# Causal attention and a small feed-forward layer on eight cores: the last sequence's first block of queries is attended last

## The chip, the cores and the metric

The kernel runs on the 8 cores of one Trainium2 chip (trn2). Each core gets 4 of the 32 sequences, and no core talks to another. The metric is the device time in microseconds (us) of the slowest core, lower is better.

A core has these engines: TensorE (PE in the profile, with its weight loads as PEld), VectorE (DVE), ScalarE (ACT), GpSimd (POOL) and SyncE (SP), whose queue issues nearly all transfers of this kernel in the order in which they stand.

## The reference

```python
x = x + attention(layernorm(x))         # x: 32 sequences x 2048 tokens x 1024, f32
x = x + ffn(layernorm(x))

# attention, 16 heads of 64
qkv = encodings @ attn_w.T + attn_b     # split per head into q, k, v
mask = arange(n)[:, None] <= arange(n)[None, :]          # key <= query
scores = where(mask, einsum('bhki,bhqi->bhkq', k, q) / 8, -10000.0)
probs = softmax(scores, axis=2)         # over the keys
out = einsum('bhkq,bhkl->bhql', probs, v) @ out_w.T + out_b

# feed-forward: 1024 -> 64 features, each through its own 16 hidden units, -> 1024
s = x @ Win + bin_
g = einsum('btmh,mh->btm', relu(s[..., None] * W1 + b1), W2) + b2
out = g @ Wout + bout
```

## The kernel before

A sequence is cut into 4 blocks of 512 tokens. A **stage** is one such block: stages 0 to 3 are sequence 0, and so on to 15. Within its sequence a stage has a group, `i % 4`, and since the mask is causal a block of group g is attended over 4(g + 1) tiles of 128 keys: group 0 has little attention, a fourth block (group 3) has most.

For stage i the steps are, by the names in the code:

- `LX`, `LS`, `LR`, `LN`, `T1` (with 0 as their second number): load rows, first layer norm (statistics and the normalising itself on VectorE, the root on ScalarE), transposing DMA into the single buffer `s_xlnT`.
- `QK` u k: one chain of 8 matmuls for a pair of heads u, queries (k = 0) or keys (k = 1), 16 chains. `V` t r: values, 8 chains. Results leave PSUM over VectorE (sometimes ScalarE), and `IN` spreads them by DMA into `s_qx` and `s_k`.
- `S`: scores of a burst of slots (1024 columns of PSUM each, at most 3), `E`: exponential of a slot on ScalarE into `s_probs`, with the triangle masks on GpSimd, `A`: product with the values, then VectorE divides by the sum (`s_rc`, `s_combn`), and `CT` transposes by DMA into `s_ct`.
- `OP`: output projection, 8 chains, added on VectorE to the rows in `s_xr`, which `LXR` loaded once more and to which GpSimd added the bias (`XB`). Then the second layer norm and its transpose (`LS`, `LR`, `LN` with 1, `T2`), and the feed-forward part: `SC` (a chain), `RE` (8 on ScalarE), `FA` (8 on VectorE), `FD`, `FG`, `WO` (8 single matmuls) and `ST`, the store. For the last two stages a chain `FC` on TensorE stands for `FA`, `FD` and `FG`.

So a stage has 272 matmuls that are not attention. They fill TensorE between the bursts of attention. What fills attention of stage i is set out in `stage(i)`: the second half of V(i), QK(i, 7), then `out_projection` and `ffn` of stage i - 1, then most of QK and V of stage i + 1. V and QK of i + 1 can't start before `T1` of i + 1, and `T1` waits for the last chains that read `s_xlnT` for stage i.

The order is made ahead of the run by `Plan`, a list scheduler in the program with its own costs. Its `attend` walks over the bursts. For each block it computes a pace, the work to be filled in over the ScalarE time of the block, and lets `fill` put in chains until that pace is met:

```python
att = [self.cost(m) for m in mine]
total = sum(x[2] * x[3] for x in self.work) + sum(c[0] for c in att)
pace = total / sum(c[1] for c in att)
```

The last stage, 15, is a fourth block. It is attended in two halves of 256 queries (blocks 15 and 16 of `blocks(nst)`), so that the output projection of its first two tiles can stand in its second half. Its last two tiles, and what follows them, stand behind all attention. Nothing of a stage 16 is there to fill it.

## Time and profile before

| | |
|---|---|
| time, median of 3 runs | 1795.86 us (1795.42 to 1800.53) |
| the profiled execution | 1791.34 us |
| span of its slowest core (core 3) | 1789.8 us |
| spans of the 8 cores | 1773.7 to 1789.8 us |
| mean granted TensorE clock of core 3 | 0.976 |
| TensorE matmul busy | 1653.0 us, 92% of the span |
| ScalarE busy | 1193.5 us, 67% |
| VectorE busy | 1000.8 us, 56% |
| GpSimd busy | 504.4 us, 28% |

The shares are means over stages of different kinds. A stage is found in the trace by VectorE's division behind each head's product (line 1090): 16 of them end a block. Matmuls overlap in the pipeline, so that a busy time of TensorE counts the tail of the last matmul of each run too.

### The profile page before, as it was taken

What the parts mean: (1) busy time and instruction counts of PE and PEld (TensorE: products, weight loads), DVE (VectorE), ACT (ScalarE), POOL (GpSimd) and SP (SyncE); (2) the same over time, 40 slices, a digit from 0 to 9 for tenths busy, and PEclk for the clock granted to TensorE, in tenths of its full rate; (3) what the DMA queues carried; (4) which work ended last, traced back from release to release, by engine and by line L of the source; (5) the groups of instructions that cost most, each with busy time, mean ns of one, the idle gap of its engine ahead of it and who ended that gap; (6) DMA issues with size and microseconds to landing.
All of it is one profiled execution on the core that took longest, in us unless ns stands there. A gap on an engine that the chain in (4) does not pass through costs nothing.

```text
span 1789.8 us, 41542 instructions; the slowest of 8 cores (1773.7 to 1789.8 us)
## 1 busy us (share of the span) xinstructions
PE 1653.0 (92%) x15922; PEld 790.1 (44%) x15922; DVE 1000.8 (56%) x1962; ACT 1193.5 (67%) x1537; POOL 504.4 (28%) x665
## 2 busy tenths in 40 slices
PE   5789999999999899999999899999899999999875
PEld 2334444444444344444444344444444444445442
DVE  3455846464476757536457675736437774644322
ACT  1225678799726467889854476889963566877893
POOL 1333231311422341321331423131142324251120
PEclk9889999999999999999999999999999999999897
DMA  8794543541445444433433636334325544351211
GB/s 160 161 142 127 166 85 85 130 99 40 131 109 149 127 138 114 130 63 87 124 84 95 172 84 165 89 116 113 95 69 129 154 107 140 68 154 31 91 44 39
DMA packets 329749, 197.10 MB, mean 110 GB/s; under 512 B 285583, under 2 KB 301967, under 8 KB 329552
## 3 DMA queue, kind: packets, MB, share of 16 engines
q1 hardware_dynamic: 323808, 185.43, 40.0%
q0 software_dynamic: 4656, 8.92, 3.5%
q8 instruction: 128, 2.10, 0.5%
q14 instruction: 69, 0.57, 0.1%
q10 hardware_dynamic: 1088, 0.09, 0.0%
HBM read 85.03 MB, written 33.55 MB: 66 GB/s over the span
## 4 chain that ended last, share of the span: by engine, by line
PE 67%; ACT 8%; DVE 8%; DMA 7%; issue 6%; SPq 3%; POOL 1%; DVEq 0%; ACTq 0%; POOLq 0%
PE psF L920 28%; PE psS L920 13%; PE psS L950 13%; PE psO L974 12%; ACT s_probs L1191 5%; ACT s_ct L1213 2%; DVE s_xr L1137 2%; DVE s_xln L1124 2%; DVE s_st L1105 2%; SPq L895 2%; DMA s_xlnT<-s_xln 1%; DMA s_k<-s_kst 1%; DMA s_ct<-s_xln 1%; DMA s_xr<-x 1%; POOL s_probs L1268 1%
## 5 line engine op out<-in xcount | busy, mean ns | idle before, releaser
L1191 ACT ACTIVATE s_probs<-psS 128x1024 bf16<-128x1024 f32 (+2 forms) x1248 | 1069.1, 918 | 480.0 <-PE psS L950 446.9
L1268 POOL TENSOR_TENSOR s_probs<-s_probs,s_tril 128x256 bf16<-128x256 bf16 x512 | 348.1, 698 | 1159.1 <-ACT s_probs L1191 1158.3
L974 PEld LDWEIGHTS psO<-s_v,s_probs 128*128 128x128 bf16 x8704 | 323.6, 98 | 177.2 <-issue 110.3
L974 PE MATMUL psO<-s_v,s_probs 128*128 128x65 bf16 x8704 | 374.7, 195 | 13.0 <-DVE s_combn L1094 8.8
L950 PE MATMUL psS<-s_q,s_k 64*128 64x512 bf16 (+2 forms) x1392 | 354.7, 339 | 30.5 <-ACT s_probs L1191 15.2
L950 PE MATMUL psS<-s_qx,s_k 64*128 64x512 bf16 (+3 forms) x1392 | 354.5, 339 | 18.1 <-ACT s_probs L1191 16.5
L920 PE MATMUL psF<-s_xlnT,s_wqk 128*128 128x512 bf16 x1176 | 291.4, 380 | 0.6 <-issue 0.3
L920 PE MATMUL psF<-s_ow,s_ct 128*128 128x512 bf16 x680 | 174.8, 389 | 8.7 <-DVE s_xr L1137 5.6
L920 PE MATMUL psS<-s_xlnT,s_wqk 128*128 128x512 bf16 x744 | 179.8, 380 | 2.6 <-ACT s_probs L1191 2.0
L950 PEld LDWEIGHTS psS<-s_q,s_k 64*128 64x128 bf16 x1392 | 100.1, 94 | 161.8 <-issue 83.1
L920 PE MATMUL psF<-s_wv,s_xlnT 128*128 128x512 bf16 x624 | 157.3, 383 | 11.3 <-DVE s_v L1069 5.3
L950 PEld LDWEIGHTS psS<-s_qx,s_k 64*128 64x128 bf16 x1392 | 99.0, 94 | 131.5 <-ACT s_probs L1191 59.4
L1276 POOL TENSOR_TENSOR s_xr<-s_xr,s_ob 128x512 f32<-128x512 f32 x124 | 141.0, 1163 | 49.5 <-DMA s_xr<-x 49.5
L920 PEld LDWEIGHTS psF<-s_xlnT,s_wqk 128*128 128x128 bf16 x1176 | 100.9, 98 | 109.1 <-issue 12.6
L1137 DVE TENSOR_TENSOR s_xr<-psF,s_xr 128x512 f32<-128x512 f32 x137 | 93.0, 679 | 60.6 <-PE psF L920 48.0
L1090 DVE RECIPROCAL s_rc<-psO 128x4 f32<-128x4 f32 (+1 forms) x272 | 47.8, 176 | 136.3 <-PE psO L974 135.5
L1094 DVE TENSOR_TENSOR s_combn<-psO,s_rc 128x256 bf16<-128x256 f32 (+1 forms) x272 | 111.2, 409 | 10.5 <-DMA s_ct<-s_combn 1.2
L1060 DVE TENSOR_SCALAR s_kst<-psF,s_bqk 128x512 bf16<-128x512 f32 x70 | 52.4, 749 | 115.2 <-PE psF L920 115.1
L1069 DVE CAST s_v<-psF 128x512 bf16<-128x512 f32 x81 | 55.9, 690 | 102.1 <-PE psF L920 101.7
L1213 ACT ACTIVATE s_ct<-s_xln,s_b,s_w 128x512 bf16<-128x512 f32 (+1 forms) x136 | 101.4, 804 | 9.1 <-DVE s_xln L1143 9.1
L1060 DVE TENSOR_SCALAR s_q<-psF,s_bqk 128x512 bf16<-128x512 f32 x79 | 58.8, 744 | 86.6 <-PE psF L920 86.4
L920 PEld LDWEIGHTS psS<-s_xlnT,s_wqk 128*128 128x128 bf16 x744 | 66.9, 98 | 80.9 <-issue 10.1
(86 smaller groups left out, 1234.3 us busy)
## 6 DMA issues: line engine op xcount, KB each, us to landing
s_xl<-x SPq DMA_DIRECT2D x64, 512.0 KB, 4.4
s_xr<-x SPq DMA_DIRECT2D x64, 512.0 KB, 5.7
out<-s_xr SPq DMA_DIRECT2D x62, 512.0 KB, 3.4
s_qx<-s_q SPq DMA_DIRECT2D x256, 64.0 KB, 2.0
s_k<-s_kst SPq DMA_DIRECT2D x512, 32.0 KB, 1.9
s_wqk<-wqk_p POOLq DMA_DIRECT2D x8, 512.0 KB, 8.1
s_ct<-s_combn SPq DMA_TRANSPOSE x136, 2.3
s_wv<-wv_r POOLq DMA_DIRECT2D x4, 512.0 KB, 8.7
```

The costliest lines, as they stand in the source:

```text
L920: mm = e.matmul(psF[f][0:rows, 0:mv.shape[-1]], lhs(c), mv, start=c == 0, stop=c == 7, skip_group_check=True)
L950: mm = e.matmul(psS[:, o:o + nq], s_k[lo:lo + 64, ko:ko + 128], q[lo:lo + 64, u * QB + q0:u * QB + q0 + nq], start=True, stop=True, skip_g ...
L974: mm = e.matmul(psO[:, k * 65:(k + 1) * 65], P[:, o:o + 128], s_v[:, (kt * NH + at.h) * 65:(kt * NH + at.h + 1) * 65], start=opening, stop ...
L1060: w.on(e.tensor_scalar(dst, psF[f], bias, None, ALU.add), *filled(key)).then_inc(free[f], 1)
L1069: w.on(e.tensor_copy(dst, src), *filled(key)).then_inc(free[f], 1)
L1090: w.on(e.reciprocal(rc, ov[:, :, 64:65]), attended, task_end[a]).then_inc(recipd, 1)
L1094: w.on(e.tensor_tensor(dst, ov[:, :, 0:64], rc.broadcast_to([128, nt, 64]), ALU.mult), recipd, head + 1).then_inc(normed, 1)
L1137: w.on(e.tensor_tensor(xr, psF[bank[key]], xr, ALU.add), *filled(key)).then_inc(free[bank[key]], 1)
L1191: w.on(e.activation(s_probs[k % PB][:, c0:c1], psS[:, o + c0:o + c1], AF.Exp, bias=0.0, scale=0.125), scored, k + 1).then_inc(expd, 1)
L1213: e.activation(s_ct[i % 2][:, a * QB + tk.start:a * QB + tk.stop], s_s[i][:, tk], AF.Relu, bias=s_b1[:, a:a + 1], scale=s_w1[:, a:a + 1]). ...
L1268: made = w.on(e.tensor_tensor(dg, dg, tri, ALU.mult), expd, k + 1)
L1276: e.tensor_tensor(x, x, s_ob[:, c], ALU.add).then_inc(biased, 1)
```

## The change

There are now 17 stage numbers, 0 to 16 (`nst` is 17). The last sequence has stages 12 to 16:

- Stage 12 is its first block and makes keys and values only (`has_queries` is false for it). It has no attention, no output projection and no feed-forward part at its place.
- Stages 13, 14 and 15 are its second, third and fourth block, as before, but the fourth is attended whole.
- Stage 16 is its first block again: its rows are loaded, normalised and transposed a second time, it makes queries only (`has_keys` is false), and is attended last in two halves of 256 queries over the keys that stage 12 made. A burst of such a half takes two heads.

The rows of stage 16 for the residual go into `s_wv` and its normalised rows into `s_wqk`, since the weights there have no further use. `LXR` of stage 16 waits for the last V chain of stage 15, `LN` of stage 16 for its QK chains. `FC` is used for stage 16 alone: stages 14 and 15 have `FA`, `FD` and `FG` on VectorE like the others.

Between the attention of stage 11 and that of stage 13 stands `keys_alone`. The pace is changed too: `LATER` takes 8 us of work out of what is to be filled into blocks of group 1 and of group 2, and what is not filled stays for the next block; stage 14 leaves 10 us more. In the two halves at the end the pace is zero or less, so that chains are filled in only where TensorE would wait.

```diff
-    return [(i, 0, 4) for i in range(nst - 1)] + [(nst - 1, 0, 2), (nst - 1, 2, 2)]
+    return [(i, 0, 4) for i in range(nst - 1) if has_queries(i, nst)] + [(nst - 1, 0, 2), (nst - 1, 2, 2)]
...
+def has_queries(i, nst):
+
+    return i != nst - 5
...
+def has_keys(i, nst):
+
+    return i != nst - 1
...
     if nt < 4:
-        for h in range(NH):
-            sl = half_block(h, past, t0)
-            out += [sl[n:n + 2] for n in range(0, len(sl), 2)]
+        for h in range(0, NH, 2):
+            out.append(half_block(h, past, t0) + half_block(h + 1, past, t0))
         return out
...
+LATER = (0.0, 8.0, 8.0, 0.0)
+LATER_END = 10.0
+LATER_KEYS = 0.0
...
 def on_vector(i, nst):
 
-    return i < nst - 2 and i % NG in VECTOR
+    return i < nst - 1 and has_queries(i, nst) and i % NG in VECTOR
...
+    def keys_alone(self, i):
+
+        for t in range(4):
+            self.v(i, t, 1)
+        self.qk(i, 7)
+        for u in range(3):
+            self.qk(i + 1, u)
+        for t in range(4):
+            self.v(i + 1, t, 0)
+        for u in range(3, 7):
+            self.qk(i + 1, u)
+        self.out_projection(i - 1, i - 1, range(4))
+        self.ffn(i - 1, 0, range(4))
...
+                if bu.nt < 4:
+                    total = 0.0
+                total -= LATER[group(bu.i, nst)] + (LATER_END if bu.i == nst - 3 else 0.0) + \
+                    (LATER_KEYS if bu.i == nst - 7 else 0.0)
                 pace = total / sum(c[1] for c in att)
...
+            if alone:
+                self.keys_alone(bu.i + 1)
+                self.limit = 1e9
+                scores(n + 1)
+                self.limit = 0.0
...
-    nst = nseq * NG
+    nst = nseq * NG + 1
...
         def row(i, t):
-            return s_xl[t] if i == nst - 1 and t < 2 else s_xr[t]
+            return s_wv[:, t * 2048:(t + 1) * 2048].bitcast(F32) if i == nst - 1 else s_xr[t]
+
+        def normed_row(i, t):
+
+            return s_wqk[:, t * 1024:(t + 1) * 1024] if i == nst - 1 else s_xln[1][t % 2]
```

Where it moves instructions, first place: TensorE at the end of the attention of stage 11. Before, the scores of the first burst of stage 12 (L950) stand ahead of the last product of stage 11 (L974, x10), and a part of a chain follows it:

```order
L974 MATMUL psO<-s_v,s_probs 128x65 x24
L950 MATMUL psS<-s_q,s_k 128x512
L950 MATMUL psS<-s_qx,s_k 128x384
L950 MATMUL psS<-s_qx,s_k 128x256
L950 MATMUL psS<-s_q,s_k 128x128
L950 MATMUL psS<-s_q,s_k 128x256
L950 MATMUL psS<-s_qx,s_k 128x128
L950 MATMUL psS<-s_qx,s_k 128x512
L950 MATMUL psS<-s_q,s_k 128x384
L974 MATMUL psO<-s_v,s_probs 128x65 x10
L920 MATMUL psF<-s_wv,s_xlnT 128x512 x6
```

Of the changed kernel, from the last product of stage 11 (here L1050; L996 is the chains' line, `s_wv` the values, `s_wqk` queries and keys, `s_ow` the output projection):

```order
L1050 MATMUL psO<-s_v,s_probs 128x65 x10
L996 MATMUL psF<-s_wv,s_xlnT 128x512 x8
L996 MATMUL psS<-s_wv,s_xlnT 128x512 x8
L996 MATMUL psF<-s_wv,s_xlnT 128x512 x8
L996 MATMUL psS<-s_wv,s_xlnT 128x512 x8
L996 MATMUL psF<-s_xlnT,s_wqk 128x512 x8
L996 MATMUL psS<-s_ow,s_ct 128x512 x8
L996 MATMUL psF<-s_ow,s_ct 128x512 x8
L996 MATMUL psS<-s_ow,s_ct 128x512 x8
L996 MATMUL psF<-s_wv,s_xlnT 128x512 x8
L996 MATMUL psS<-s_ow,s_ct 128x512 x8
```

There are 145 such matmuls in one row, up to the first scores of stage 13; the longest such row before, outside the start of the program, has 58.

Second place: the end of the program on TensorE. Before, behind the last product:

```order
L974 MATMUL psO<-s_v,s_probs 128x65 x31
L920 MATMUL psF<-s_ow,s_ct 128x512 x8
L920 MATMUL psS<-s_ow,s_ct 128x512 x8
L920 MATMUL psF<-s_ow,s_ct 128x512 x8
L920 MATMUL psS<-s_ow,s_ct 128x512 x8
L920 MATMUL psF<-s_ct,s_win 128x256 x8
L920 MATMUL psF<-s_ct,s_fmat 128x256 x8
```

Of the changed kernel, behind the last product (L1107 is `WO`; those between the `s_ow` chains are of stage 15):

```order
L1050 MATMUL psO<-s_v,s_probs 128x65 x7
L996 MATMUL psF<-s_ow,s_ct 128x512 x8
L996 MATMUL psS<-s_ow,s_ct 128x512 x8
L996 MATMUL psF<-s_ow,s_ct 128x512 x8
L1107 MATMUL psS<-s_wout,s_g 128x512 x2
L1107 MATMUL psF<-s_wout,s_g 128x512
L1107 MATMUL psS<-s_wout,s_g 128x512 x2
L1107 MATMUL psF<-s_wout,s_g 128x512
L1107 MATMUL psS<-s_wout,s_g 128x512 x2
L996 MATMUL psF<-s_ow,s_ct 128x512 x8
L996 MATMUL psF<-s_ct,s_win 128x256 x8
L996 MATMUL psF<-s_ct,s_fmat 128x256 x8
```

Behind these stand the four `WO` of the first half, and then `SC`, `FC` and `WO` of the second half. So the output matmuls of one whole stage and the feed-forward part of a first half have come behind the last product.

Third place: VectorE behind its last division. Before, it has the four additions of the output projection (L1137), the statistics (L1105, L1108) and the normalising (L1124):

```order
L1094 TENSOR_TENSOR s_combn<-psO,s_rc 128x2x64
L1137 TENSOR_TENSOR s_xr<-psF,s_xr 128x512
L1137 TENSOR_TENSOR s_xr<-psS,s_xr 128x512
L1105 BN_STATS s_st<-s_xr 128x6 x2
L1108 BN_AGGR s_mv<-s_st 128x2
L1137 TENSOR_TENSOR s_xr<-psF,s_xr 128x512
L1137 TENSOR_TENSOR s_xr<-psS,s_xr 128x512
L1105 BN_STATS s_st<-s_xr 128x6 x2
L1108 BN_AGGR s_mv<-s_st 128x2
L1124 TENSOR_SCALAR s_xln<-s_xr,s_mv,s_rs 128x512 x4
```

Of the changed kernel, from the same division (L1234 is `FA`, L1241 `FG`, L1181 and L1184 the statistics, L1204 the normalising, L1217 the additions, those into `s_xr` of stage 15):

```order
L1170 TENSOR_TENSOR s_combn<-psO,s_rc 128x2x64
L1234 SCALAR_TENSOR_TENSOR s_xln<-s_ct,s_w,s_xln 128x512 x6
L1181 BN_STATS s_st<-s_wv 128x6 x2
L1184 BN_AGGR s_mv<-s_st 128x2
L1217 TENSOR_TENSOR s_wv<-psF,s_wv 128x512
L1217 TENSOR_TENSOR s_wv<-psS,s_wv 128x512
L1241 SCALAR_TENSOR_TENSOR s_g<-s_xln,s_b 64x512
L1204 TENSOR_SCALAR s_wqk<-s_wv,s_mv,s_rs 128x512 x2
L1217 TENSOR_TENSOR s_wv<-psF,s_wv 128x512
L1217 TENSOR_TENSOR s_xr<-psS,s_xr 128x512 x2
L1217 TENSOR_TENSOR s_xr<-psF,s_xr 128x512
L1217 TENSOR_TENSOR s_xr<-psS,s_xr 128x512 x2
```

Three more additions into `s_xr`, two halves of a normalising, one addition into `s_wv` and then the two statistics of the last two tiles follow. What stood directly behind the last division has other work ahead of it now.

## Rows read from the trace of the kernel before

**Rows 1.** Busy time by stage of the program; each row is a stretch from:to, its length, then each engine.

```profile
core 3: us, PE busy (x) PEld busy (x) DVE busy (x) ACT busy (x) POOL busy (x), PEclk, DMA share, GB/s
347.50:479.80 132.30, 126.29 (x1460) 63.04 (x1459) 64.57 (x123) 118.21 (x145) 32.46 (x43) 1.00 0.35 90
...
969.20:1082.20 113.00, 104.88 (x865) 46.58 (x863) 80.14 (x149) 62.59 (x89) 31.27 (x40) 0.97 0.50 135
...
1193.70:1324.50 130.80, 125.96 (x1459) 63.02 (x1458) 63.71 (x122) 118.01 (x144) 30.48 (x40) 1.00 0.36 91
1324.50:1389.70 65.20, 61.80 (x447) 28.37 (x446) 44.28 (x93) 25.57 (x37) 21.39 (x32) 1.00 0.45 103
1389.70:1499.40 109.70, 102.15 (x865) 45.87 (x864) 79.69 (x149) 62.65 (x89) 31.31 (x40) 1.00 0.53 139
1499.40:1610.50 111.10, 109.54 (x1142) 53.76 (x1141) 55.95 (x107) 88.86 (x109) 44.30 (x52) 1.00 0.42 112
1610.50:1687.50 77.00, 69.30 (x793) 35.87 (x793) 31.15 (x73) 59.91 (x78) 10.98 (x16) 0.91 0.13 32
1687.50:1755.80 68.30, 54.39 (x798) 30.30 (x797) 20.00 (x57) 60.93 (x73) 15.36 (x20) 0.94 0.23 74
1755.80:1789.80 34.00, 15.49 (x52) 5.69 (x52) 11.22 (x22) 4.54 (x10) 0.00 (x0) 0.65 0.15 49
```

**Rows 2.** TensorE's waits from 1610.5 us to the end: total us, times, longest.

```profile
PE psS L950 <- ACT s_probs L1191: 15.6, 37, 1.4
PE psF L920 <- DMA s_ct<-s_xln: 9.8, 2, 8.6
...
PE psF L920 <- DMA s_ct<-s_combn: 3.0, 1, 3.0
```

**Rows 3.** TensorE in order of time: a run of projection matmuls in stage 12.

```profile
1361.03 7.07 PE L920 MATMUL psS<-s_xlnT,s_wqk 128*128 128x512 bf16 x32 [0.51 <-ACT s_probs L1191]
```

**Rows 4.** Matmuls of line 920 alone from 1389.7 to 1499.4 us.

```profile
1389.70:1499.40 109.70, 70.67 (x305) 27.23 (x304) 1.00 0.53 139
```

**Rows 5.** TensorE's waits from 1389.7 to 1499.4 us, one line.

```profile
PE psF L920 <- DVE s_xr L1137: 2.3, 1, 2.3
```

**Rows 6.** Exponentials of stage 12, then of 1610.5 to 1687.5 us: busy us, mean ns.

```profile
L1191 ACT ACTIVATE s_probs<-psS 128x896 bf16<-128x896 f32 x16 | 14.7, 917 | 31.2 <-PE psS L950 27.3 <-PE psO L974 3.8
L1191 ACT ACTIVATE s_probs<-psS 128x768 bf16<-128x768 f32 x8 | 6.4, 803 | 0.3 <-PE psO L974 0.3
...
L1191 ACT ACTIVATE s_probs<-psS 128x384 bf16<-128x384 f32 x16 | 7.8, 490 | 0.0
```

**Rows 7.** VectorE's groups from 1610.5 us to the end: busy us, mean ns.

```profile
L1094 DVE TENSOR_TENSOR s_combn<-psO,s_rc 128x128 bf16<-128x128 f32 x32 | 9.3, 291 | 1.1
L1137 DVE TENSOR_TENSOR s_xr<-psS,s_xr 128x512 f32<-128x512 f32 x13 | 8.8, 687 | 7.8 <-PE psS L920 6.9 <-PE psS L1031 0.8
L1105 DVE BATCH_NORM_STATS2 s_st<-s_xr 128x6 f32<-128x512 f32 x12 | 7.7, 680 | 0.0
...
L1124 DVE TENSOR_SCALAR s_xln<-s_xr,s_mv,s_rs 128x512 bf16<-128x512 f32 x12 | 6.4, 601 | 2.0 <-ACT s_rs L1208 2.0
L1090 DVE RECIPROCAL s_rc<-psO 128x2 f32<-128x2 f32 x32 | 5.4, 167 | 44.4 <-PE psO L974 44.3
```

**Rows 8.** VectorE's groups of the feed-forward part from 1324 to 1500 us.

```profile
L1154 DVE SCALAR_TENSOR_TENSOR s_xln<-s_ct,s_w,s_xln 128x512 f32<-128x512 bf16 x14 | 11.5, 821 | 0.5 <-ACT s_ct L1213 0.3
...
L1161 DVE SCALAR_TENSOR_TENSOR s_g<-s_xln,s_b 64x512 bf16<-64x512 f32 x2 | 1.7, 850 | 1.3 <-DMA s_xln<-s_xln 1.3
```

**Rows 9.** TensorE in order of time, the end of the program.

```profile
1755.15 0.56 PE L974 MATMUL psO<-s_v,s_probs 128*128 128x65 bf16 x7 [1.13 <-POOL s_probs L1268]
1758.74 3.45 PE L920 MATMUL psF<-s_ow,s_ct 128*128 128x512 bf16 x8 [3.03 <-DMA s_ct<-s_combn]
...
1775.93 1.86 PE L920 MATMUL psF<-s_ct,s_win 128*128 128x256 bf16 x8 [8.56 <-DMA s_ct<-s_xln]
```

**Rows 10.** VectorE in order of time, the last statistics.

```profile
1769.33 0.21 DVE L1108 BATCH_NORM_AGGREGATE s_mv<-s_st 128x2 f32<-128x12 f32 x1
```

207 lines of the change are left out of this document (118 added, 89 removed).

## The prediction, written before the changed kernel had run

> **What bounds the kernel now.** I read the stages first [rows 1], with TensorE's share in each. In a full stage TensorE is the bound: 125.96 of 130.8 us in stage 11 (a fourth block), 109.54 of 111.1 in stage 14, 61.8 of 65.2 in stage 12. ScalarE comes close in fourth blocks alone, 118.0 of 130.8 us. The last three stretches are different. From 1610.5 us TensorE has 139.2 of 179.3 us, and its granted clock means 0.91, 0.94 and 0.65. In the second half of the last fourth block (68.3 us) ScalarE is busy for 60.9 us, TensorE for 54.4. The waits of that stretch say why [rows 2]: 15.6 us in 37 waits for the exponentials, then 9.8 us for the transposes of the second layer norm and 3.0 us for that of the attention result. There is no next stage whose projections could fill the largest attention of the program, so ScalarE sets its time.
>
> **The price of a matmul that is not attention.** 32 in one run take 7.07 us from the first start to the last end [rows 3]. The last one's own latency is in that; a chain of 8 in a dense run starts 1.73 us after the one ahead (1.89 us alone, less 0.16 of tail), so one is 0.216 us.
>
> **The sum** follows the slowest core's span, 1789.8 us. The counts of matmuls come from TensorE's order before and now (a stage has 272).
>
> (a) Up to the start of stage 11's attention nothing is removed or added, but 40 matmuls fewer stand there now (3072 against 3112), as `LATER` hands them on. 1193.7 - 40 x 0.216 = 1185.1 us. Within each of sequences 0 to 2 `LATER` moves 32 to 40 matmuls, 7 to 9 us, from the second block into the fourth. TensorE bounds both (104.9 of 113.0 us, 126.3 of 132.3) [rows 1], so I cost the move at nothing. Cover that could be lost: the 4 to 8 us that TensorE idles in either. A gain is bounded by the idle of the fourth blocks, some 5 us each, of which better filling may remove a part; a loss by the same size in second blocks, where VectorE has 80.1 us of a stage that now shrinks from 113 to about 104. I take 0, with -4 to +9 for the three together.
>
> (b) From there to the last product of stage 15 the program has four blocks of attention: stages 11, 13, 14, 15. Their stretches before are 130.8, 109.7, 111.1, and for a whole fourth block 130.8 again: 482.4 us. They held 272 + 321 + 272 + 272 = 1137 matmuls (stage 13 by its own count, 305 chains' matmuls [rows 4] and 16 of `WO`). Now the order has 402 + 262 + 264 + 239 = 1167, since the keys and values of stage 12, 128 matmuls, are in there but its queries and its output projection aren't. 30 more are 6.5 us. In the last of them, 239 matmuls leave TensorE at about 126.0 - 33 x 0.216 = 118.9 us, level with ScalarE's 118.0. I therefore expect that block to lose its margin, at most 5 us, and count none of it, since its own 4.8 us of idle is already in the 130.8.
>
> A run of 145 matmuls now stands with no attention beside it. That costs no ScalarE time that is missed later. But `T1` of stage 13 can go only when V and QK 7 of stage 12 are through, and the attention that hid its four transposes is gone. Behind them lie all of stage 13's chains; what covers them is the output projection of stage 11, 8 chains or 13.8 us, and V as its tokens land. The nearest wait is that of TensorE for a transpose [rows 2]: 8.56 us in the worst case with nothing to cover it [rows 9]. Bounds are 0 and two such waits, 17. I take 4. Against it stands a wait that goes: TensorE waited 2.3 us in stage 13 for an addition of stage 12's output projection [rows 5], whose rows came late; that projection is now elsewhere. The last product of stage 15: 1185.1 + 482.4 + 6.5 + 4 - 2.3 = 1675.7 us.
>
> The second loading of the first block is new work: 4 transfers of 512 KB, 4 transposes on SP's queue, and on VectorE 4 statistics and 4 normalisings, 4 x (1.57 + 1.20) = 11 us [rows 7]. It falls in stage 15, where VectorE had 64 us of 131 in the fourth blocks before [rows 1] and TensorE's 118 us hide it; SP's other issues there are as before. The four `LXR` of stage 16 wait only for V chains long done, so they hold nothing behind them. I cost both at nothing; without the cover, if the transposes came late for the last queries, it would be up to 11 us, which (c) would show. `FC` becoming `FA`, `FD`, `FG` takes 8 matmuls from TensorE for stage 14, already in the counts, and gives VectorE some 6.5 us for it and as much for stage 15 [rows 8].
>
> (c) From there to the last product of stage 16. Work on TensorE: 105 matmuls (1 of stage 16's queries, 64 of `OP` 15, 8 of `SC` 15, 32 of `OP` 16), 22.7 us, and attention of group 0. Stage 12 has 61.8 us; 224 of its 447 matmuls are attention (160 products, 64 scores), so the 223 others took 48.2 us and attention 13.6. Sum 36.3 us. VectorE has 32 divisions at 0.167 + 0.291, 12 additions at 0.687, 5 statistics (two at 0.680 and a small one), 4 normalisings of two at 0.601, and two `FA`: about 14.7 + 8.2 + 7.8 + 4.8 + 1.7 = 37 us [rows 7, 8]. ScalarE has 16 exponentials of 384 columns and 16 of 896, 7.8 + 14.7 = 22.5 us against 21.1 for the block whole [rows 6], and 4 of `RE`. Two engines at 37 us that hand each head back and forth don't overlap fully: TensorE had 90% of the stretch from 1610.5 and 80% of the next [rows 1]. 36.3 / 0.9 = 40.3 is the low end; the high is 36.3 / 0.65 = 56, with 0.65 as a share midway between 0.80 and the last stretch's 0.46 (15.49 of 34.0). I take 44.3, a share of 0.82, near the 0.80 of the stretch that is most like it, and add nothing for the clock, which the same rows contain (0.91 to 0.94).
>
> (d) From the last product to the end. Before, 34.0 us: the transpose 3.03, four chains, the statistics, 8.56 to the transposed rows, then `SC`, `RE`, `FC`, `WO`, the store [rows 9]. The second statistics end 13.8 us behind the product (1769.54 - 1755.71) [rows 10]. Now VectorE stands in the order with 6 `FA` ahead, 4.9 us; one statistics, 1.6; five additions of `OP`, 3.4; `FG`, 0.85; two normalisings, 2.4; seven or eight additions of stage 15's `WO`, 5.5; then the two statistics, 3.1. That is 21.7 us dense after the division, less 0.6 for what the pipeline hides, against 13.8: 7.3 more. The first half's `SC`, `RE` and `FC` lie in front of those of the second half and hold them for about 0.7 us. 34.0 + 8.0 = 42.0 us. Bounds: 34, if the feed-forward part of stage 15 is through sooner, and 52, if `FD`, a transfer, keeps `FG` waiting and the two halves' `RE` (4 us each) follow one another.
>
> Sum: 1675.7 + 44.3 + 42.0 = 1762.0 us, 27.8 less than 1789.8. The profiled execution took 1791.34 us, 1.5 more than its span; less 27.8 it is 1763.5. The median of the runs shown is 1795.86, 4.5 above the profiled one, so on the median's scale I expect 1768.
>
> **A rule of the Trainium skill against it.** In stage 12, with all eight cores at the same work, 32 matmuls run at 0.216 us each [rows 3] and the granted clock of the stage is 1.00 [rows 1]. The Trainium skill, TensorE: Matmul & The Clock Gate, Part 1, says that once three cores of a die run dense matmuls a current limit takes the whole die to 13/16 of the clock; by that the 167 matmuls in and around the run without attention would take 8.3 us more, an estimate from that figure. The trace so far disagrees with it, in a run of 32.
>
> **Rivals.**
> 1. The moved work costs: second blocks of sequences 0 to 2 don't shrink by what leaves them, because VectorE (80.1 us of 113.0) becomes their bound, and the last stage stalls at its high end. +9 and +12: 1789 on the median's scale at worst, about 1779 with half of it. For: 8 us of idle in such stages already. Against: fourth blocks keep their gain.
> 2. A slower clock in the run without attention: all cores do 145 to 167 matmuls with nothing between. At a mean clock of 0.91 the 167, 36.1 us, take 3.6 us more, at 0.65 19 us (both clocks in [rows 1]): 1772 to 1787. For: no run in the middle of the program is that long. Against: 7.07 us for 32 [rows 3]. (This is where the limit of the Trainium skill's page TensorE: Matmul & The Clock Gate, Part 1, would show.)
> 3. Slower than before: stage 13's rows are late. The transposes wait for the last chain of stage 12, TensorE runs out of output projection, and its clock falls to 1.2 GHz, as it did in the last three stretches where its share was below 0.9. At half clock the 167 matmuls around the run take 36 us more and the time is 1804. It decides from 33 us on (27.8 and 0.3% of 1796, 5.4). For: nothing else covers the run. Against: in stage 12 TensorE kept a clock of 1.00 with 3.4 us idle.
> 4. Nothing gained: the attention of a fourth block is bound by ScalarE whole as in halves, and (c) and (d) together take 108 us and not 86, because each division, addition and statistic of two stages meets in VectorE. Then 1790 to 1796.
>
> **How the numbers follow.** The forecast, 1755 to 1774, gets 0.62; rivals 1 and 2 together, 1774 to 1789, 0.24; rival 4 0.07; rival 3 0.07. Two measurements of this kernel can't be told apart under about 0.3%, 5.4 us, so faster means below 1790.5: 0.62 + 0.24, and a little of rival 4, 0.87. No change gets 0.06, slower 0.07. The range must reach into rival 1; adding the unknowns of (a) to (d) as squares gives -14 and +20 around 1768: 1754 to 1788, with some 0.15 outside.
>
> **What would show it.** By VectorE's divisions: stage 11's last product should stand near 1311 us (248 matmuls are left in it, 24 fewer), stage 13's first product about 38 us later with ScalarE all but idle between and TensorE above 0.9; stage 15's last product near 1676, its stretch 120 to 126 us with both engines near 118; then 44 and 42 us. Waits for exponentials after stage 15 should be under 8 us against 15.6. It is wrong if second blocks of sequences 0 to 2 stay at 113 us, if TensorE waits for transposes or shows half clock between stages 11 and 13, or if the last two parts exceed 100 us.

## The result, and the profile after

| | before | after |
|---|---|---|
| median of 20 runs | 1804.07 us | 1794.63 us |
| the profiled execution | 1791.34 us | 1794.56 us |
| span of its slowest core | 1789.8 us (core 3) | 1793.0 us (core 5) |
| median span of the 8 cores in it | 1786.0 us | 1781.2 us |

The ratio of the times is 0.9956, with a 95% interval of 0.9942 to 0.9969: about 7.9 us of 1796 gained, where 28 were forecast. (Executions with a disturbed die are in the medians of 20 and not in the ratio.) The profiled execution of before, 1791.34 us, is quicker than each of its 20 runs (the lowest is 1795.42), that of after stands at its median. So these two executions differ by 3.2 us the other way, 11 us away from the ratio's gain.

One core's stage can be 5 us off another's. So from here on a stretch is the median over the 8 cores of one trace. It reaches from VectorE's division behind the last product of one block to that of the next, and the last one to the end. These are the terms (a) to (d) of the forecast:

| us | before | forecast | after |
|---|---|---|---|
| (a) to the last product of stage 10 | 1184.3 | -8.6 | 1182.7 |
| of it stages 1 to 8 | 832.3 | no change | 837.8 |
| (b) from there to the last product of stage 15 | 418.7 | 490.6 | 493.8 |
| (c) to the last product of stage 16 | 145.8 (both halves) | 44.3 | 59.2 |
| (d) to the end | 34.0 | 42.0 | 46.2 |

Before, (b) had three blocks of attention beside stage 12. The 490.6 are the forecast's 482.4 + 6.5 + 4 - 2.3. The term (c) lost 15 us, (a) 7, (d) 4 and (b) 3. The end of the trace of before is itself a quick one: e3 below has the same end, and its two halves and the rest take 184.1 us against 179.8.

The stretches of the slowest core of after (columns as in [rows 1]): stage 3, stage 7, stage 8, stage 11, the run without attention with stage 13, stage 15, the two halves of stage 16, and the rest:

```profile
core 5: us, PE busy (x) PEld busy (x) DVE busy (x) ACT busy (x) POOL busy (x), PEclk, DMA share, GB/s
338.90:479.50 140.60, 134.60 (x1499) 66.06 (x1498) 66.90 (x127) 118.82 (x146) 36.04 (x46) 1.00 0.41 90
763.80:904.10 140.30, 132.89 (x1493) 65.76 (x1492) 67.69 (x127) 118.61 (x146) 39.40 (x49) 1.00 0.42 106
904.10:974.80 70.70, 67.15 (x472) 30.37 (x471) 50.42 (x104) 28.69 (x40) 21.63 (x32) 1.00 0.42 100
1189.50:1318.80 129.30, 121.94 (x1437) 61.68 (x1436) 61.97 (x120) 116.18 (x142) 26.15 (x37) 1.00 0.34 75
1318.80:1448.20 129.40, 124.37 (x957) 54.57 (x956) 80.78 (x153) 61.61 (x85) 37.03 (x46) 0.97 0.54 128
1562.10:1686.70 124.60, 119.80 (x1429) 60.58 (x1428) 54.43 (x103) 117.97 (x144) 31.95 (x43) 1.00 0.34 75
1686.70:1718.90 32.20, 24.12 (x142) 9.73 (x140) 15.56 (x48) 7.71 (x17) 18.96 (x24) 0.79 0.62 185
1718.90:1746.70 27.80, 21.76 (x217) 11.31 (x216) 20.93 (x58) 16.92 (x23) 17.05 (x21) 0.88 0.26 58
1746.70:1793.00 46.30, 26.89 (x80) 8.90 (x80) 29.27 (x51) 10.36 (x22) 3.05 (x3) 0.65 0.40 118
```

The main mechanism is there: the last fourth block takes 124.6 us with TensorE busy for 119.8 of them, where its two halves took 145.3 us with TensorE at 123.7 in [rows 1]. ScalarE's work is the same to 3 us (120.8 and 117.97); what has gone is most of its waiting for scores, here in before (1610.5 to 1755.8 us) and in after (1562.1 to 1686.7 us):

```profile
ACT s_probs L1191 <- PE psS L950: 23.3, 33, 2.7
ACT s_probs L1271 <- PE psS L1026: 5.2, 15, 1.0
```

ScalarE still comes close to setting the block's time. In e2 below TensorE is busy for 7.7 us less in it, and it is no shorter:

```profile
1568.60:1693.00 124.40, 112.11 (x1368) 58.75 (x1384) 49.84 (x98) 116.76 (x141) 27.05 (x38) 0.97 0.31 79
```

The losses are just as plain. The fourth blocks of stages 3 and 7 take 140.6 and 140.3 us against 132.3 and 131.0. In the two halves of stage 16 TensorE has a granted clock of 0.79 and 0.88, and VectorE is busy for 36.5 of 60.0 us.

What TensorE waits for in these halves stands first in its waits (total us, times, longest), answering to [rows 2]:

```profile
PE psO L1050 <- DVE s_combn L1170: 12.8, 9, 4.2
PE psF L996 <- DVE s_wv L1217: 0.6, 1, 0.6
```

and VectorE's own waits in the same stretch:

```profile
DVE s_rc L1166 <- PE psO L1050: 7.7, 11, 1.6
DVE s_combn L1170 <- DMA s_ct<-s_combn: 7.3, 3, 3.6
```

No wait for an exponential is left. A product waits because `psO` still holds the head before it; VectorE, which has to empty it, waits for a transpose that has to empty `s_combn`.

### The profile page after: what moved, and what is told of

Its sections match the earlier page's. It is cut to its first block, busy times and chain, and to the rows that moved or that the text cites. A ratio compares the mean times of both kernels' runs of the same rounds, so it can differ in the third digit from the quotient of the medians.

```text
span 1793.0 us, 41205 instructions; the slowest of 8 cores (1775.9 to 1793.0 us)
## 1 busy us (share of the span) xinstructions
PE 1653.4 (92%) x15722; PEld 781.7 (44%) x15722; DVE 1016.5 (57%) x1992; ACT 1195.1 (67%) x1547; POOL 503.5 (28%) x665
## 4 chain that ended last, share of the span: by engine, by line
PE 57%; DVE 12%; DMA 11%; SPq 7%; ACT 6%; issue 6%; POOL 1%; DVEq 0%; ACTq 0%; POOLq 0%
PE psF L996 25%; PE psS L1026 11%; PE psO L1050 11%; PE psS L996 9%; ACT s_probs L1271 4%; SPq L971 3%; DVE s_st L1181 3%; DVE s_xr L1217 3%; DVE s_xln L1204 3%; DMA s_xlnT<-s_xln 2%; ACT s_ct L1293 2%; DMA s_k<-s_kst 1%; DMA out<-s_xr 1%; DMA s_xr<-x 1%; DMA s_ct<-s_xln 1%
## 5 line engine op out<-in xcount | busy, mean ns | idle before, releaser
L1050 PEld LDWEIGHTS psO<-s_v,s_probs 128*128 128x128 bf16 x8704 | 324.6, 98 | 191.3 <-issue 111.9
L1050 PE MATMUL psO<-s_v,s_probs 128*128 128x65 bf16 x8704 | 371.9, 195 | 26.2 <-DVE s_combn L1170 19.4
L1026 PE MATMUL psS<-s_q,s_k 64*128 64x512 bf16 (+3 forms) x1296 | 348.8, 352 | 26.1 <-DMA s_k<-s_kst 12.9
L1026 PE MATMUL psS<-s_qx,s_k 64*128 64x512 bf16 (+3 forms) x1296 | 348.8, 352 | 10.0 <-ACT s_probs L1271 7.6
L996 PE MATMUL psF<-s_xlnT,s_wqk 128*128 128x512 bf16 x1272 | 316.1, 381 | 5.6 <-DVE s_kst L1136 2.6
L996 PE MATMUL psF<-s_ow,s_ct 128*128 128x512 bf16 x736 | 193.4, 395 | 14.5 <-DVE s_xr L1217 9.5
L996 PE MATMUL psF<-s_wv,s_xlnT 128*128 128x512 bf16 x656 | 166.5, 386 | 4.3 <-DMA s_xlnT<-s_xln 2.2
L996 PEld LDWEIGHTS psF<-s_xlnT,s_wqk 128*128 128x128 bf16 x1272 | 109.7, 98 | 126.9 <-issue 17.2
L996 PE MATMUL psS<-s_xlnT,s_wqk 128*128 128x512 bf16 x648 | 157.3, 380 | 2.4 <-ACT s_probs L1271 1.5
L1026 PEld LDWEIGHTS psS<-s_qx,s_k 64*128 64x128 bf16 x1296 | 93.4, 94 | 125.0 <-issue 57.7
L1217 DVE TENSOR_TENSOR s_xr<-psF,s_xr 128x512 f32<-128x512 f32 x139 | 94.7, 681 | 63.6 <-PE psF L996 44.8
L1136 DVE TENSOR_SCALAR s_kst<-psF,s_bqk 128x512 bf16<-128x512 f32 x81 | 60.6, 748 | 101.5 <-PE psF L996 101.4
L996 PEld LDWEIGHTS psF<-s_ow,s_ct 128*128 128x128 bf16 x736 | 63.8, 100 | 90.7 <-issue 23.5
```

The costliest lines, as they stand in the source:

```text
L996: mm = e.matmul(psF[f][0:rows, 0:mv.shape[-1]], lhs(c), mv, start=c == 0, stop=c == 7, skip_group_check=True)
L1026: mm = e.matmul(psS[:, o:o + nq], s_k[lo:lo + 64, ko:ko + 128], q[lo:lo + 64, u * QB + q0:u * QB + q0 + nq], start=True, stop=True, skip_g ...
L1050: mm = e.matmul(psO[:, k * 65:(k + 1) * 65], P[:, o:o + 128], s_v[:, (kt * NH + at.h) * 65:(kt * NH + at.h + 1) * 65], start=opening, stop ...
L1136: w.on(e.tensor_scalar(dst, psF[f], bias, None, ALU.add), *filled(key)).then_inc(free[f], 1)
L1217: w.on(e.tensor_tensor(xr, psF[bank[key]], xr, ALU.add), *filled(key)).then_inc(free[bank[key]], 1)
```

## The experiments

Each is an edit of the kernel after, unless another is named. Every ratio is to the kernel before, from runs on the same chip, with its 95% interval; the experiments ran on three chips. A tenth of a per cent is 1.8 us. The intervals are 0.1 to 0.4% wide to each side, and those of neighbouring experiments mostly overlap: where two are compared, the ratios alone do not tell them apart, and the comparison rests on the stretches of one trace each. The columns are the medians over the cores, as above.

| | ratio | (a) | of it 1 to 8 | (b) | (c) | (d) | (c) + (d) |
|---|---|---|---|---|---|---|---|
| after | 0.9956 | 1182.7 | 837.8 | 493.8 | 59.2 | 46.2 | 105.2 |
| e1_rows_early | 0.9936 | 1183.2 | 839.2 | 493.6 | 53.1 | 45.8 | 99.0 |
| e2_no_later | 0.9979 | 1186.6 | 832.7 | 501.2 | 54.9 | 43.5 | 98.4 |
| e4_fc_on_tensor | none (one run) | 1181.4 | 836.1 | 492.9 | 58.9 | 44.1 | 102.8 |
| e5_rows_swapped | 0.9939 | 1183.2 | 838.5 | 492.8 | 54.5 | 45.0 | 99.5 |
| e6_rows_early_late_filling | 0.9909 | 1174.0 | 832.9 | 495.8 | 53.5 | 45.7 | 99.2 |
| e7_four_divided | 0.9947 | 1182.8 | 838.4 | 493.6 | 52.9 | 48.0 | 100.7 |
| e8_all_three | 0.9909 | 1177.3 | 831.9 | 494.7 | 53.9 | 45.2 | 99.0 |
| e9_two_product_banks | 0.9882 | 1178.8 | 831.6 | 494.3 | 42.7 | 55.8 | 98.5 |
| e10_end_gets_none | 0.9923 | 1175.9 | 832.0 | 499.9 | 54.1 | 44.7 | 98.8 |
| e11_last_block_whole | 0.9948 | 1179.6 | 833.8 | 493.5 | 29.9 | 76.4 | 106.8 |
| e12_banks_buffers_fc | 0.9847 | 1177.7 | 833.5 | 493.2 | 28.8 | 62.0 | 90.8 |
| e13_banks_fc | 0.9873 | 1178.3 | 832.4 | 494.1 | 42.5 | 49.6 | 92.1 |
| e14_banks_four_divided | 0.9879 | 1178.6 | 832.8 | 495.2 | 28.8 | 68.0 | 96.8 |

The first stage is the same in all of them and scatters from 127.0 to 130.6 us, which (a) contains; the column beside it doesn't. e3, an edit of the kernel before, is not in the table and stands below.

### The stops in the halves of stage 16

SyncE's queue on the slowest core of after, from the last product of stage 15 on (start, duration of the issue, what is issued):

```profile
1685.67 1.53 SPq L986 DMA_DIRECT2D out<-s_xr  x2
1687.41 2.28 SPq L958 DMA_TRANSPOSE s_ct<-s_combn  x1
1689.79 0.51 SPq L931 DMA_DIRECT2D s_xr<-x  x1
...
1692.88 0.52 SPq L931 DMA_DIRECT2D s_xr<-x  x1
1694.99 1.16 SPq L958 DMA_TRANSPOSE s_ct<-s_combn  x1
1696.25 0.52 SPq L931 DMA_DIRECT2D s_xr<-x  x1
1696.82 1.72 SPq L931 DMA_DIRECT2D s_wv<-x  x3
1699.82 1.84 SPq L958 DMA_TRANSPOSE s_ct<-s_combn  x1
```

The transfers of the same stretch (issues, KB each, median us from issue to landing):

```profile
s_xr<-x SPq DMA_DIRECT2D x4, 512.0 KB, 5.1
s_wv<-x SPq DMA_DIRECT2D x4, 512.0 KB, 7.1
out<-s_xr SPq DMA_DIRECT2D x3, 512.0 KB, 6.1
s_ct<-s_combn SPq DMA_TRANSPOSE x9, 3.9
```

The rows of stage 15 and of stage 16 and the stores of stage 14 come together there, and a transpose of divided heads among them lands 3.9 us after its issue. From 1740 to 1760 us of the kernel before, with no such traffic, the same kind took less:

```profile
s_ct<-s_combn SPq DMA_TRANSPOSE x3, 2.3
```

With two buffers VectorE's third pair has to wait for the first one's transpose, and TensorE's next product, 0.4 us later, for VectorE. This happens twice in the first half. First VectorE, then TensorE, in order of time; the transpose that ends the first of these stops was issued at 1687.41 us, 6.2 us before VectorE goes on:

```profile
1693.62 0.29 DVE L1170 TENSOR_TENSOR s_combn<-psO,s_rc 128x128 bf16<-128x128 f32 x1 [3.57 <-DMA s_ct<-s_combn]
...
1706.52 0.29 DVE L1170 TENSOR_TENSOR s_combn<-psO,s_rc 128x128 bf16<-128x128 f32 x1 [2.53 <-DMA s_ct<-s_combn]
```

```profile
1694.06 0.32 PE L1050 MATMUL psO<-s_v,s_probs 128*128 128x65 bf16 x3 [4.22 <-DVE s_combn L1170]
...
1695.86 2.75 PE L996 MATMUL psF<-s_ow,s_ct 128*128 128x512 bf16 x6
...
1702.75 1.46 PE L996 MATMUL psF<-s_ow,s_ct 128*128 128x512 bf16 x6
...
1706.95 0.32 PE L1050 MATMUL psO<-s_v,s_probs 128*128 128x65 bf16 x3 [2.75 <-DVE s_combn L1170]
```

A stop costs more than its own length. Behind the first one six matmuls of a chain take 2.75 us, 7 us later six of the same kind take 1.46: behind the stop of 4.22 us TensorE ran at its lower level, 1.2 GHz, and then at 2.4 GHz again.

Two edits take traffic out of the stretch, one gives room for it.

**e1: stage 16's rows earlier.** They get a queue of their own in the planner, ahead of the others.

```diff
-    QUEUES = (..., "XB", "ST", "LXR",
+    QUEUES = (..., "XB", "ST", "LXL", "LXR",
...
-            self.side("LXR", "SP", ("LXR", i, t, 0), after, 0.5, 5.5)
+            self.side("LXL" if i == nst - 1 else "LXR", "SP", ("LXR", i, t, 0), after, 0.5, 5.5)
```

> The changed kernel with one edit: the four loads of stage 16's rows (512 KB each) leave the queue behind the loads for stage 15 and are issued early in the attention of stage 15. Everything else stands as it was. Theory A (transfers in the way): at the start of stage 16's attention four loads for stage 15, four for stage 16 and two stores share the DMA engines with the transposes of the divided heads, which then take 5 to 6.6 us instead of 2.3; only two buffers hold divided heads, so VectorE and with it TensorE stop. Then the first half (32.0 us, median of the cores) should fall by 4 to 8 us and the waits of the division for the transpose from 7.3 to under 4 us. Theory B (two engines that hand each head back and forth): VectorE and TensorE simply don't overlap; the first half stays at 31 to 33 us. Theory C (clock): the half-clock stretch stays whatever the loads do, same as B. By A the ratio to before falls from 0.9956 to about 0.992, by B and C it stays.

Measured: 0.9936 [0.9911, 0.9961], 3.6 us better than after by ratios that overlap; (c) is 6.1 us shorter, 5.7 of it in the first half (32.0 to 26.3 us). On its slowest core:

```profile
core 0: us, PE busy (x) PEld busy (x) DVE busy (x) ACT busy (x) POOL busy (x), PEclk, DMA share, GB/s
1683.40:1710.60 27.20, 21.46 (x140) 9.13 (x140) 15.43 (x49) 7.71 (x17) 18.95 (x24) 0.87 0.47 143
1710.60:1737.60 27.00, 20.96 (x213) 11.35 (x216) 20.82 (x57) 16.85 (x23) 16.96 (x21) 0.87 0.27 60
```

The transfers fall from 185 to 143 GB/s in the first half, the transposes in it land after 2.3 us (median of eight; 3.7 in after), and it is 5.0 us shorter. But only the second stop is gone. VectorE's waits for a transpose are 4.4 us, not under 4, and the longest stop stays as it was:

```profile
DVE s_combn L1170 <- DMA s_ct<-s_combn: 4.4, 2, 3.5
PE psO L1050 <- DVE s_combn L1170: 9.8, 9, 4.2
```

**e5: the two sets of rows swapped.** Stage 15's rows go to the weights' space, as soon as its last V chain is through, and stage 16's into `s_xr` behind the stores.

```diff
-            return s_wv[:, t * 2048:(t + 1) * 2048].bitcast(F32) if i == nst - 1 else s_xr[t]
+            return s_wv[:, t * 2048:(t + 1) * 2048].bitcast(F32) if i == nst - 2 else s_xr[t]
...
+            elif i == nst - 2:
+                after = tuple(("PE", ("V", i, q, 1)) for q in range(4))
...
+                after = (("ST", nst - 3, t, 0), ("CT", nst - 2, 2 + t, 0))
```

> The changed kernel with the residual rows of its last two stages in each other's place: stage 15's rows go into the space of the value weights and are loaded early in stage 15, stage 16's rows go into the ordinary buffers and are loaded one after each second pair of heads in the first half. So no load waits for a store ahead of a transpose at the start of stage 16's attention. Theory A (transfers, and loads that wait for stores, in front of the transposes): early loading of stage 16's rows alone took the first half from 32.0 to 26.3 us and left one stop of 4.2 us behind the loads for stage 15; now that goes too: first half 21 to 24 us, both halves 48 to 50 us against 59.1. Theory B (what is left is VectorE and TensorE handing heads over): first half stays at 26 us or above.

Measured: 0.9939 [0.9926, 0.9953], (c) 4.7 us and (d) 1.2 us shorter. The same as e1 and half of what theory A said: the first half takes 25.5 us. And yet the first stop is nearly gone too. VectorE's waits for a transpose are 1.1 us in both halves (median of the cores; 7.6 in after, 4.2 in e1).

**e7: four buffers for divided heads** in stage 16 (two of them in `s_kst`, which is free by then), with the traffic as in after.

```diff
+        def divided(unit):
+            late = unit - NP * (nst - 2)
+            return (s_combn + s_kst)[late % 4] if late >= 0 else s_combn[unit % 2]
...
-                        s_combn[unit % 2][:, 0:nt * 128]).then_inc(ct_in[unit % 2], 16)
+                        divided(unit)[:, 0:nt * 128]).then_inc(ct_landed(unit), 16)
```

> The changed kernel with four buffers instead of two for divided heads in stage 16 alone (the two staging buffers for keys are free by then); loads and stores stay where they were. Theory A1 (the transposes are late and two buffers can't cover it): waits of the division for a transpose, 7.3 us in the slowest core, fall below 1.5 us, both halves together from 59.1 to 48 to 52 us. Theory A2 (the late transposes hold the output projection as well, which needs all eight of stage 15): 54 to 57 us. Theory B (hand-over of heads, not buffers): above 57 us.

Measured: 0.9947 [0.9924, 0.9970]. (c) is 6.3 us shorter, (d) 1.8 longer, so less of it reaches the end. By theory A1 the two halves would have taken 48 to 52 us. One wait of VectorE of this kind is left on the slowest core, 3.0 us where there were three with 7.3; it is the first stop, in which the second pair still goes into the buffer of stage 15's last one:

```profile
DVE s_combn L1189 <- DMA s_ct<-s_combn: 3.0, 1, 3.0
```

Three different edits each take 4.7 to 6.3 us from (c). The next one joins two of them:

**e8: e5 and e7 with the late filling of e6 (below)**

```diff
+            return (s_combn + s_kst)[late % 4] if late >= 0 else s_combn[unit % 2]
...
+            return s_wv[:, t * 2048:(t + 1) * 2048].bitcast(F32) if i == nst - 2 else s_xr[t]
...
+                total -= LATER[group(bu.i, nst)] * (bu.i > nst - 10) + ...
```

> The three together: rows of the last two stages swapped and loaded early, four buffers for divided heads in stage 16, LATER from the third sequence on. If the three causes are separate: 4 us from the filling, 9 to 12 us from stage 16's halves, so the ratio is 0.986 to 0.990. If swapped rows and four buffers heal the same stop, the halves come to 46 to 49 us and the ratio to 0.988 to 0.991. If stage 16's halves can't go below 50 us, because VectorE has 37 us and ScalarE 22 us in them and each head passes through both, 0.991 or more.

Measured: 0.9909 [0.9896, 0.9923], as e6, which has e1 alone; (c) 53.9 against 53.5 us. The edits are not additive: shown. What all three take away is the second stop, but that they heal one and the same stop is not the whole of it. On the slowest core of e8 hardly a wait for a transpose is left, and the halves are no shorter for it:

```profile
DVE s_combn L1191 <- DMA s_ct<-s_combn: 1.0, 1, 1.0
```

In e2 below this wait is gone on all eight cores, with no edit of rows or buffers, and the halves take 54.9 us. So late transposes cost some 5 us of the 59, and at 53 to 55 us something else holds the halves. That is the third case of the expectation.

### The work left for fourth blocks

**e2: no work left** for them in any sequence:

```diff
-LATER = (0.0, 8.0, 8.0, 0.0)
+LATER = (0.0, 0.0, 0.0, 0.0)
```

> The changed kernel with LATER at zero for second and third blocks; the 10 us left by stage 14 stay. It prices the moved filling. Theory A (the move costs): stretches of stages 1 to 10 summed 1054.3 us before and 1051.8 after, although 40 matmuls, 8.6 us, had been handed on, so the move costs 6 us there; without it they sum to about 1054, with the 40 matmuls back, and the kernel ends 4 to 8 us earlier, ratio about 0.992. Theory B (noise of the cores): it is worth nothing, ratio 0.995 to 0.997. Theory C (the fourth blocks gain by it): without it fourth blocks idle more and the time is 2 to 5 us longer. In every case second blocks go back to 111 us (median) and fourth blocks to 131.

Measured: 0.9979 [0.9953, 1.0004], 4 us slower than after, so the 4 to 8 us of theory A did not come. Stages 1 to 8 take 832.7 us again, 5.1 less than after. But (b) is 7.4 us longer and what `LATER` had left for stages 11 on comes back into (a). Stage 11 shows why it pays there:

```profile
1191.40:1318.80 127.40, 113.95 (x1377) 58.71 (x1395) 59.77 (x116) 116.88 (x144) 30.48 (x40) 1.00 0.35 87
```

It has lost stage 12's queries, so TensorE has 113.95 us of work there and ScalarE 116.88. With the handed-on matmuls it takes 128.3 us, with none 127.4. Counted in the traces, matmuls of chains and of `WO` by stretch (medians of the cores) show where the work comes from and goes to:

| | stages 1 to 8 | 9 and 10 | 11 | 12 and 13 | 14 | 15 |
|---|---|---|---|---|---|---|
| before | 2157 | 591 | 272 | - | - | - |
| after | 2178 | 532 | 257 | 407 | 264 | 241 |
| e2 | 2157 | 591 | 215 | 448 | 264 | 198 |

Twice some 42 matmuls are handed on and are nearly free. Stages 9 and 10 give them to stage 11. Stage 13 gives others, of its own, to stage 15: its stretch is 8.4 us shorter for it (128.3 against 136.7), and stage 15 takes 124.7 us with them and 124.8 without. In stages 3 and 7 TensorE has no such room, and each matmul lengthens the block.

**e3: the kernel before, with `LATER` alone** in sequences 0 to 2:

```diff
+LATER = (0.0, 8.0, 8.0, 0.0)
...
+                total -= LATER[bu.i % NG] if bu.i < nst - NG else 0.0
```

> The kernel before with that part of the change alone: 8 us of filling left over by second and third blocks of sequences 0 to 2, nothing else changed. Theory A (the move costs): second blocks 8 us shorter, fourth blocks 9.5 us longer, third blocks 1 to 2 us longer, so 2 us a sequence and 6 in all: ratio 1.002 to 1.004. Theory B: ratio 1.000 within its interval. Theory C (a gain): 0.997 to 0.999.

Measured: 1.0031 [1.0015, 1.0047], slower by itself, as theory A said. Stages 1 to 8: 837.3 us, +5.0; the fourth block of stage 11, here with a full stage to come, 140.8 against 130.6.

**e6: e1 with `LATER` only where it pays**, in the last two sequences:

```diff
-                total -= LATER[group(bu.i, nst)] + (LATER_END if bu.i == nst - 3 else 0.0) + \
+                total -= LATER[group(bu.i, nst)] * (bu.i > nst - 10) + (LATER_END if bu.i == nst - 3 else 0.0) + \
```

> As the kernel with stage 16's rows loaded early, and LATER only from the second block of the third sequence on (stages 9, 10, 13, 14). Theory A (moved filling costs 2 to 3 us a sequence where the fourth block has its full work, but pays for the fourth block of the third sequence, which has lost the queries of stage 12 and is bound by ScalarE at 127 us with or without 40 more matmuls): stages 1 to 7 return to 98, 112.5, 132, 69.4, 112, 111, 131 us, 766.6 in sum against 766.2 + 8.6 of a moved chain, so 4 us less for sequences 0 and 1, stages 11 and 12 stay at 128 and 128 us, ratio 0.990 to 0.992. Theory B (the fourth blocks gain what the second lose): same as with LATER everywhere, 0.9936.

Measured: 0.9909 [0.9893, 0.9926], 4.8 us better than e1, with 832.9 us in stages 1 to 8 against 839.2. This kernel is the base of e9 to e14.

**e10: e6 without the 10 us that stage 14 leaves:**

```diff
-LATER_END = 10.0
+LATER_END = 0.0
```

> As the kernel with rows early and LATER from the third sequence on, but stage 14 doesn't leave the extra 10 us for stage 15 (LATER_END zero; its 8 us stay). Theory A (stage 15 is bound by ScalarE at 118 us and more, as stage 11 was at 127 with 40 matmuls more or less, so the work that it gets is free there): without it stage 14 grows by about 10 us, stage 15 stays near 123 to 125, and the kernel is 5 to 9 us slower, ratio 0.994 to 0.996. Theory B (TensorE bounds both): stage 15 falls by the same 10 us, ratio stays at 0.991.

Measured: 0.9923 [0.9905, 0.9941], between the two theories. Only 16 matmuls came back to stage 14, which is 3.2 us longer (116.3), and stage 15 is no shorter without them (125.9 against 124.6). (b) is 4.1 us longer in all. The ratios' intervals overlap, the stretches say that the 10 us are worth having.

### What else is in the last two stretches

**e4: `FC` on TensorE for stages 15 and 16**, an edit of the kernel after; the kernel before had it so for its last two. It takes `FA`, `FD` and `FG` of stage 15 off VectorE:

```diff
-    return i < nst - 1 and has_queries(i, nst) and i % NG in VECTOR
+    return i < nst - 2 and has_queries(i, nst) and i % NG in VECTOR
```

> The changed kernel with the sum over hidden units of stage 15 done by a chain on TensorE (FC), as the last stages before had it, not by eight instructions on VectorE. It tells what VectorE's load costs at the end. Theory A (VectorE sets the end): six of those eight stand behind the last product, 4.9 us, with a transfer and one more instruction, so the last stretch falls from 46.2 to 40 to 42 us. Theory B (the order of transposes and of the two halves' ScalarE work sets it): it falls by less than 2 us.

Measured in one run: (c) 58.9 and (d) 44.1 us, 2.4 less together. Little by itself, and near theory B.

**e11: the last block whole.** One block of 512 queries in place of two halves, so that all of its output projection stands behind it:

```diff
-    return [...] + [(nst - 1, 0, 2), (nst - 1, 2, 2)]
+    return [...] + [(nst - 1, 0, 4)]
...
-        self.out_projection(nst - 1, nst - 1, range(2, 4))
-        self.ffn(nst - 1, 1, range(2, 4))
+        self.out_projection(nst - 1, nst - 2, range(4))
+        self.ffn(nst - 1, 0, range(4))
```

> As the kernel with rows early and LATER from the third sequence on, but stage 16 is attended whole, not in two halves, with one feed-forward pass of 512 tokens; its first transposed rows wait for SC of stage 15. It prices the halving. Heads divided fall from 32 to 16. Theory B (the hand-over of 32 heads costs stage 16 its time): the attention of stage 16 falls from 53.5 to 35 to 42 us, the last stretch grows from 45.7 to 58 to 66 us (eight chains of output projection, 14 us, and four tiles of statistics behind the last product): together 96 to 104 us against 99.2. Theory H (halving pays since it takes half of the tail away): together 106 us or more.

Measured: 0.9948 [0.9928, 0.9968] against 0.9909 with halves. The attention is through in 29.9 us, but 76.4 follow: 106.8 against 99.2. Halves are right there, by 7 us. (The transposes of stage 16's normalised rows wait for `SC` of stage 15 here, and in all that follow. That wait is in their last stretches and no run has it alone.)

**e9: two banks for products.** In stage 16 every second head's product goes into `psF[2]`, so that TensorE need not wait for VectorE to divide the head before:

```diff
+        for f in range(2 if self.two_banks else 3):
...
-                            w.wait_ge(normed, head)
+                            w.wait_ge(normed, head - (head > NH * (nst - 2)))
...
+                                out = psF[2] if bu.i == nst - 1 and at.h % 2 else psO
```

> As the kernel with rows early and LATER from the third sequence on (ratio 0.9909; its last three stretches 26.3, 27.2, 45.7 us, 99.2 together), with one edit: in stage 16 the products of odd heads go to a second PSUM bank (one that chains of projections used), so that a head's product needn't wait for the division of the head ahead. The chains have two banks there, not three. Theory B (each head passes from TensorE to VectorE and back, 32 times, and this is the floor of 53 us for both halves): the two halves fall to 38 to 46 us; what was filled in beside them moves behind, so the last stretch grows, and the three together fall to 90 to 95 us. Theory V (VectorE's own 36 to 40 us of work and its order are the floor): the three together stay within 97 to 100 us, whatever the split.

Measured: 0.9882 [0.9861, 0.9903]. (c) falls by 10.8 us and (d) grows by 10.1. Most of that is moved work: only 66 matmuls of chains stand in the halves where e6 has 108, and the 42 others, 9.1 us of work, stand behind. There TensorE waits for `s_g` of stage 15, the end of VectorE's `FA`, `FD`, `FG`, in one piece. Its waits from 1676.8 us to the end on the slowest core:

```profile
PE psF L1117 <- DVE s_g L1252: 8.5, 1, 8.5
PE psO L1060 <- DVE s_combn L1181: 7.7, 4, 3.1
```

So freeing the hand-over from its one bank gives 0.7 us in all, and theory V holds. Each of the two waits left has an edit above:

**e13: e9 and `FC` on TensorE** (the edit of e4 on e9):

```diff
+        for f in range(2 if self.two_banks else 3):
...
-    return i < nst - 1 and has_queries(i, nst) and i % NG in VECTOR
+    return i < nst - 2 and has_queries(i, nst) and i % NG in VECTOR
```

> The kernel with two product banks (last three stretches 98.5 us) with the sum over hidden units of stage 15 on TensorE, and the two buffers for divided heads as before. The kernel with both further edits has 90.8 us. Theory V (VectorE's load and the chain through FA, the transfer and FG hold the end): this one alone gives most of it, 91 to 94 us. Theory A (late transposes with two buffers hold the halves): 96 to 98 us.

**e14: e9 and four buffers** (the edit of e7 on e9):

```diff
+        for f in range(2 if self.two_banks else 3):
...
+            return (s_combn + s_kst)[late % 4] if late >= 0 else s_combn[unit % 2]
```

> The kernel with two product banks (98.5 us) with four buffers for divided heads in stage 16 and the sum over hidden units of stage 15 on VectorE as before. Theory A: with the hand-over of the bank gone the two buffers are what stops each head, so the halves fall from 42.7 to about 29 us as in the kernel with all three, and the three stretches together to 91 to 95 us. Theory V: the halves fall but all of it moves behind them, together 96 to 98 us.

**e12: e9 and both:**

```diff
+        for f in range(2 if self.two_banks else 3):
...
+            return (s_combn + s_kst)[late % 4] if late >= 0 else s_combn[unit % 2]
...
+    return i < nst - 2 and has_queries(i, nst) and i % NG in VECTOR
```

> The kernel with the second product bank, with four buffers for divided heads in stage 16 and with stage 15's sum over hidden units on TensorE as well. If VectorE sets the end, the sum on TensorE takes 6.5 us from it and the last three stretches fall to 88 to 94 us, ratio 0.985 to 0.988. If the second bank alone does it: as that kernel within 1 us. If none does, 97 to 100 us and 0.991.

Measured, (c) + (d) against e6's 99.2 us: e13 7.1 us less (0.9873 [0.9833, 0.9914]), e14 2.4 less (0.9879 [0.9847, 0.9910]), all three 8.4 less (0.9847 [0.9831, 0.9862]), and the bank alone 0.7. `FC` alone took 2.4, the bank alone next to nothing, both together 7.1: each pays more once the other wait is gone. e13 and e14 came out in theory V's ranges (92.1 and 96.8 us), e12 in that of its first case (90.8). In e12 and e14 the halves alone take 28.8 us, but they hold only some 10 matmuls of chains; the sum is what counts. The kernel with all of it on its slowest core, both halves and the rest:

```profile
core 4: us, PE busy (x) PEld busy (x) DVE busy (x) ACT busy (x) POOL busy (x), PEclk, DMA share, GB/s
1677.90:1691.90 14.00, 10.20 (x92) 4.91 (x93) 8.02 (x36) 7.21 (x16) 9.63 (x16) 0.75 0.72 198
1691.90:1706.30 14.40, 12.40 (x169) 6.98 (x166) 6.75 (x33) 12.28 (x15) 10.99 (x17) 0.77 0.49 112
1706.30:1768.20 61.90, 47.79 (x192) 18.41 (x190) 44.83 (x80) 15.82 (x32) 18.10 (x16) 0.82 0.35 104
```

with the longest of TensorE's waits in them:

```profile
PE psO L1070 <- DVE s_combn L1200: 2.5, 2, 2.3
PE psF L1013 <- DMA s_ct<-s_wqk: 1.5, 1, 1.5
```

VectorE is now busy for 59.6 of the 90.3 us and 44.83 of the last 61.9. This kernel is the quickest of the study: 1.5% under the kernel before, 1.1% under after.

## Why the prediction was wrong, by its own steps

The sign and the source of the gain were right (a fourth block attended whole), the size was not: 7.9 us by the ratio against 28. The median of 1794.63 us lies outside the range to 1788; the ratio put on 1795.86 gives 1788.0, its edge.

- **(c), the step that failed: 59.2 us where 44.3 were taken and 56 was the high end.** The count of the work was right: 109 matmuls of chains against 105, and VectorE busy for 36.5 us against 37. The forecast divided 36.3 us of TensorE work by a share of 0.82, which leaves 8.0 us of idle.

  On the slowest core the halves take 60.0 us, TensorE is busy for 45.9 and idle for 14.1. Both terms were too small, and the work by more, 9.6 us. It was priced by stages with a granted clock of 1.00; the shares of 0.80 and 0.90 came from stretches at 0.94 and 0.91, where busy time is already longer than such a price. In like terms the share was nearly right, 45.9 / 60.0 = 0.76. The forecast added nothing for the clock, but it was 0.79 and 0.88 here, and the rows above show six matmuls at 2.75 us and at 1.46. How much of the 9.6 us is the clock and how much the 32 score matmuls that two halves have more than a whole block, no run took apart.

  The idle is nearly all TensorE waiting for divided heads, 12.8 us. Two things are in it. The transposes come late: an edit against that takes 4.7 to 6.3 us off (c) (e1, e5, e7), and two such edits no more (e8). The forecast put `LXR` at nothing because it held up nothing on its queue, which is so; what it holds up is the landing of other transfers. And each head is handed over through one bank, with VectorE's `FA`, `FD` and `FG` of stage 15 in the same chain (e9, e12, e13). That this second thing makes the rest of the idle is argued; no run shows it alone. (The high end was low by its own rule as well: midway between 0.80 and 0.46 is 0.63, which gives 57.6.)
- **(d): 46.2 us for 42.0**, inside its bounds. On the slowest core TensorE waits 3.4 us for the transposes of the attention result and then 4.2 for the transposed rows of stage 16. In e4, with `FA` gone, (d) is 44.1.
- **(c) and (d) together** missed by 105.2 - 86.3 = 18.9 us, just short of rival 4's 108, and the reason that rival 4 gave, that divisions, additions and statistics of two stages meet in VectorE, is in part what e12 and e13 show: with `FC` off VectorE the two stretches are 7 us shorter. Early rows take 6.0 of the 18.9 us back (e6; 6.2 in e1), bank, buffers and `FC` 8.4 (e12 against e6). The last 4.5 stay unexplained. This is what edits win and not a split of the error: `FC` takes work off VectorE that the forecast had counted.
- **(a): `LATER` at nothing was wrong.** e3 shows its price by itself, 0.3% in time, and e6 gets 4.8 us back. The forecast's bound of +9 held it. Stages 1 to 8 took 5.5 us more in after, but they also hold 21 matmuls more, 4.5 us of work; stages 9 and 10 hold 59 fewer, 12.7 us, and are only 8.7 us shorter. By kind of block: the second blocks (stages 1, 5 and 9) lost 151 matmuls, 32.6 us of work, and shrank by 29.7, which is a part of what rival 1 had named. The fourth blocks (stages 3 and 7) gained 73, 15.8 us of work, and grew by 20.3 (132.2 and 131.0 to 141.7 and 141.8). I had put 5 us of idle in a fourth block down as room; TensorE was the bound there and the idle stayed.
- **(b): 493.8 for 490.6.** Stage 11 took 128.3 us where 1311 - 1185.1 = 125.9 were expected, stage 15 took 124.7, inside the 120 to 126; that TensorE's and ScalarE's times would be level there was right, and by e2 and e10 it is not TensorE's that sets the block.
- **The run without attention cost nothing unforeseen**, so rivals 2 and 3 fell. TensorE in order of time, from the last product of stage 11:

```profile
1318.28 1.89 PE L996 MATMUL psF<-s_wv,s_xlnT 128*128 128x512 bf16 x8
...
1326.91 1.89 PE L996 MATMUL psS<-s_ow,s_ct 128*128 128x512 bf16 x8
...
1334.85 1.90 PE L996 MATMUL psS<-s_ow,s_ct 128*128 128x512 bf16 x8 [0.87 <-DVE s_xr L1217]
...
1349.77 1.90 PE L996 MATMUL psS<-s_xlnT,s_wqk 128*128 128x512 bf16 x8 [0.33 <-DVE s_q L1136]
1351.51 0.38 PE L996 MATMUL psF<-s_wv,s_xlnT 128*128 128x512 bf16 x1
```

  The first 40 matmuls take 1326.91 - 1318.28 = 8.63 us, 0.216 each as in [rows 3]. The whole run has two waits, 0.87 and 0.33 us, and none is for a transpose; on the other cores they come to 0.3 to 1.2 us. The 4 us for the transposes were not needed. The stretch to 1354.0 us:

```profile
1318.80:1354.00 35.20, 33.90 (x157) 14.05 (x155) 24.66 (x44) 3.44 (x7) 8.51 (x8) 1.00 0.67 156
```

  The granted clock is 1.00 in that run on each of the eight cores, all at the same work, on this core with ScalarE all but idle. The limit to 13/16 of the clock, which the Trainium skill, TensorE: Matmul & The Clock Gate, Part 1, states for dense matmuls on three cores of a die, does not show in this execution's run of 145.
- **Waits for exponentials** behind stage 15 were forecast under 8 us; they are gone.

Open: 4.5 us of the last two stretches; what holds the halves at 53 to 55 us once the late transposes are gone; and why 40 and 33 handed-on matmuls, 8.6 and 7.1 us of work, cost the fourth blocks of stages 3 and 7 9.5 and 10.8 us. That the remaining 4.5 us are a chain of layer norm, transpose and feed-forward with nothing beside it is likely from [rows 9], but no run took it apart.

## What to carry to other kernels

When the end of a program gets two stages' tails in one stretch, add up the small operations of the engine that empties PSUM, and count how many buffers stand at each hand-over. Where such hand-overs stop TensorE for microseconds, price its work at the clock that rows with such stops show, not at that of a full stage: 36.3 us of work at full-clock prices took 59.2 us here. Look for what large transfers start in the same stretch as small transposes on which a buffer's release hangs, even if their queue never waits. A planner's handed-on work is free only in a block where its engine is not the bound; count the instructions block by block on both sides, and test it alone. And where an edit shortens one stretch and lengthens the next, count what moved before calling it a gain.

## What the runs showed of the hardware that I had not expected

- A transposing transfer from SBUF to SBUF lands 2.3 us after its issue when alone and 3.9 us (median of nine) among 512 KB loads and stores, at 185 GB/s over the stretch.
- Where TensorE's hand-overs stop it for up to 4.2 us at a time, its granted clock means 0.79 over 32 us, and 0.87 over 27 us where the second of the two long stops was gone (e1). In all full stages listed above it is 0.97 to 1.00.
- A second bank for products is worth little by itself: two half blocks of 16 heads each are 10.8 us shorter with it, but 9.1 us of matmuls have moved behind them, and both stretches together gain 0.7 us (e9).
